# A selective-scan and mixture-of-experts kernel: the scan's input moved from PSUM to SBUF, 1+exp of the softplus moved from SBUF to PSUM, the freed bank used for the w3 projection

## Chip, cores and metric

The kernel runs on one core of a Trainium2 chip. The metric is the device time of one execution in microseconds. Five engines work in parallel, each through its own queue of instructions in order, and they meet only at semaphores: TensorE (PE in the profile; PEld is its weight load), VectorE (DVE), ScalarE (ACT), GpSimd (POOL) and SyncE (SP), which starts most of the DMAs. Data stands in SBUF, or in the eight banks of PSUM, into which PE writes its results.

## What is computed

One layer of an adaptive-norm block over x of shape (4, 1024, 128), in float32. `mod` is six vectors per batch row, made of the condition. First a Mamba-like branch, then a mixture of experts:

```
h = layernorm(x) * (1 + ca) + sa
xc = silu(causal_conv4(h) + conv_b)
dt = softplus(xc @ x_proj_dt_w.T @ dt_proj_w.T + dt_proj_b)
dA = exp(dt[..., None] * A);  dBx = dt[..., None] * B_ssm[:, :, None, :] * xc[..., None]
h_t = dA_t * h_(t-1) + dBx_t          # 128 channels, 16 states, along 1024 steps
y_t = sum over n of h_t * C_t;  x = x + ga * (y + D_param * xc)
h = layernorm(x) * (1 + cb) + sb
scores = softmax(h @ gate_w.T); the best 2 of 8 experts, by scores + gate_b
hid = silu((h @ w1 + b1) * (h @ w3 + b3))  # H = 176 per expert
out = x + gb * (sum over experts of weight * (hid @ w2 + b2) + shared expert)
```

## The kernel before

**Tiling.** The 4096 tokens are eight chunks of 512 (`NCH` = 8, `CH` = 512), two to a batch row. Channels lie on the 128 partitions, the 512 tokens of a chunk along the free axis, so that almost every large tile is 128x512 float32. A PSUM bank holds exactly one such tile, and all eight banks are in use: `u_bank`, `in_bank`, `x2_bank`, `p3_bank`, `p1_bank`, `r_bank`, `y_bank` and `misc`.

**Order.** Each engine runs the same loop over half-steps, 32 of them to a chunk (`HALF`). Tables (`PREP`, `SCAN`, `HEAD` and the lists `Z_AT`, `S_AT`, `G_AT`) say at which half-step each piece of work is issued on each engine. Three chunks are in work at once: chunk c is scanned, chunk c+1 is prepared (norm, convolution, step sizes), and chunk c-1 goes through router and experts. The tables order the work; when a piece really runs is settled by the semaphores.

**The scan (functions `state_input`, `scan_state`, `product`).** For each of the 16 states n of a chunk, DVE first multiplies u = dt * xc, which stands in `u_bank` (PSUM), by row n of B, which stands in SBUF (`b_all`, a ring of 6), into `in_bank` (line 1157). Then it runs the scan along the 512 tokens over `decay[:, n, :]` (SBUF, made by ACT as exp(dt * A_n), line 681) and `in_bank`, into `h_s`, a ring of 4 in SBUF (line 1168). POOL multiplies h_s by C (lines 556 and 561) and adds the products of a group of states (line 565); in the first chunk of each batch row it also copies the last column of each state into `carry` (line 547), from which the next chunk's scan starts. POOL's products have both inputs in SBUF. The scan of state n waits until POOL has multiplied state n-4 (`cmul`). PE adds the groups' sums into `x2_bank` (line 856).

**The step sizes (functions `softplus_ends`, `softplus_exp`, `step_miss`, `softplus_log`, `step_size`, `step_base`, `step_sum`).** softplus(z) is computed as max(z, 0) + log(1 + exp(-|z|)) with the rounding of 1 + exp taken care of. ACT reads z from `misc` (PSUM) into `z_abs` and `z_pos`, makes exp(-|z|) in place in `z_abs` (line 666) and `one_e` = 1 + exp in SBUF (line 668). DVE computes miss = (one_e - 1) - exp (line 1080), ACT the logarithm of one_e (line 673), and DVE (one_e > 1) * log into `misc` (line 1087). POOL subtracts miss from z_pos (line 569), DVE adds both into `dt_sb` (line 1095), and at the end of the chunk it makes u = dt * xc into `u_bank` (line 1101). That last instruction opens a new chunk's scan. Lines 1080, 1087 and 1101 each have two inputs in SBUF.

**The experts (functions `experts_in`, `u3_tile`, `hidden`, `silu_tile`, `weigh`).** The 8 x 176 hidden units and the 176 of the shared expert are 13 tiles a chunk. For each tile PE makes h @ w3 in `p3_bank` with three matmuls (lines 910, 911 and 914, since weights and inputs are split in a high and a low part), ACT adds the bias and saves it in SBUF as u3 (line 689), PE makes h @ w1 in `p1_bank` (lines 918 to 920), and DVE adds its bias and multiplies (line 1177). With one bank for w3, PE waits before each tile until ACT has read the tile before (`u3_done`). The product goes through silu on ACT (line 705) and is weighed on DVE (line 1186), or for three tiles a chunk on POOL (line 581); PE multiplies by w2 into `y_bank` (line 942).

**The norms.** POOL turns the moments that DVE has taken (lines 1049 and 1056) into scale and shift by eight small operations (lines 506 to 522), once per chunk for both norms.

Of the kernel before, what the change touches and what calls it, by code (L numbers as in the profile page):

```python
# [5 lines left out]
ALU = mybir.AluOpType  # L6
ACT = mybir.ActivationFunctionType
# [7 lines left out]
P = 128  # L15
CH = 512
SUB = CH // P
NB = 4
# [21 lines left out]
HRING = 4  # L40
# [34 lines left out]
            miss=23, log=24, base=24, l_zero=25, dt=26, decay_1=27, decay_2=28, decay_3=30, decay_4=30, decay_5=31)  # L75
# [11 lines left out]
            bias=30, out_1=43, out_sum=43, out_2=53)  # L87
LAST_HEAD = dict(route_exp=14, route_1=13, route_2=13, route_3=16, route_5=18, route_t=19, route_out=21, weight=21,
                 bias=20, out_1=39, out_sum=38, out_2=40)
# [140 lines left out]
def adaln_kernel(nc, x, conv_w, conv_b, xdt_w, dt_w, dt_b, b_w, c_w, a_log, d_par, gate_w, gate_b,  # L230
# [5 lines left out]
    with ExitStack() as ctx:  # L236
        def sb(name, shape, dt=F32):
            return ctx.enter_context(nc.sbuf_tensor(name, shape, dt))

        def bank(name):  # L240
            return ctx.enter_context(nc.psum_tensor(name, [P, CH], F32))
# [6 lines left out]
        w3_hi = sb("w3_hi", [P, HA], F32R)  # L248
        w3_lo = sb("w3_lo", [P, HA], F32R)
        w2_sb = sb("w2_sb", [P, JA, P])  # L250
        vec_rows = sb("vec_rows", [32, P])
        vec = sb("vec", [P, 32])
        B1, B3, CONVB, DPAR, DTB, SB2 = 0, JA, 2 * JA, 2 * JA + 1, 2 * JA + 2, 2 * JA + 3
# [3 lines left out]
        cond_act = sb("cond_act", [NB, P])  # L257
        cond_t = sb("cond_t", [P, NB])
# [20 lines left out]
        ident = sb("ident", [P, P])  # L279
# [16 lines left out]
        z_abs = sb("z_abs", [P, CH])  # L296
        z_pos = sb("z_pos", [P, CH])
        miss, l_one = [xn[:, i, :, :].rearrange("p s d -> p (s d)") for i in range(2)]
        dt_sb = sb("dt_sb", [P, CH])
        bc_rows = sb("bc_rows", [2 * NS, CH])  # L300
        b_all = sb("b_all", [P, BRING, CH])
        c_all = sb("c_all", [P, BRING, CH])
        decay = sb("decay", [P, NS, CH])
        h_s = sb("h_s", [P, HRING, CH])
# [10 lines left out]
        u3 = work[:, ZRING + SRING + GRING:, :]  # L315
# [4 lines left out]

        r_sb = sb("r_sb", [P, VRING, CH])
        x2 = sb("x2", [P, 2, CH])
        one_e = sb("one_e", [P, CH])
        v2 = sb("v2", [P, CH])
        h2_t = sb("h2_t", [P, CH])
        h2_m = z_pos
        h2_hi = sb("h2_hi", [P, 2, CH], F32R)
# [9 lines left out]
        rw_t = sb("rw_t", [3 * E, 2, CH], BF16)  # L337

        u_bank = bank("u_bank")
        in_bank = bank("in_bank")  # L340
        x2_bank = bank("x2_bank")
        p3_bank = bank("p3_bank")
        p1_bank = bank("p1_bank")
# [49 lines left out]
        def slot(k, n):  # L393
            return (NS * k + n) % BRING
# [215 lines left out]
        def _(act):  # L610
# [53 lines left out]
            def softplus_exp(k):  # L664
                act.wait_ge(zdt_abs, k + 1)
                act.activation(z_abs[:, :], z_abs[:, :], ACT.Exp, scale=-1.0).then_inc(eneg_ready, 1)
                act.wait_ge(eneg_ready, k + 1)
                act.activation(one_e[:, :], z_abs[:, :], ACT.Identity, bias=1.0).then_inc(eone_ready, 1)

            def softplus_log(k):  # L670
                load_table(ACT.Ln)
                act.wait_ge(eone_ready, k + 1)
                act.activation(l_one[:, :], one_e[:, :], ACT.Ln).then_inc(lone_ready, 1)

            def decays(k, first, end):
                if first == 0:
# [7 lines left out]
            def u3_tile(k, q):  # L684
                g, m, j = tile(k, q), width(q), ORDER[q]
                act.wait_ge(p3_ready, g + 1)
                if g >= 2:
                    act.wait_ge(z_done, g - 1)
                act.activation(u3[0:m, g % 2, :], p3_bank[0:m, :], ACT.Identity, bias=vec[0:m, B3 + j:B3 + j + 1])\  # L689
                   .then_inc(u3_done, 1)  # L690

            def silu_tile(k, q):
# [141 lines left out]
        def _(pe):  # L834
            pe.wait_ge(id_set, 1)
            pe.wait_ge(cond_ready, 1)
            pe.transpose(in_bank[:, 0:NB], cond_act[:, :], ident[0:NB, 0:NB]).then_inc(condT, 1)
            pe.wait_ge(pr_in, 16 * 3)
            pe.transpose(misc[:, 0:2 * NS + E], proj_rows[:, :], ident[0:2 * NS + E, 0:2 * NS + E]).then_inc(projT, 1)
            pe.wait_ge(condt_ready, 1)  # L840
# [62 lines left out]
            def experts_in(k, q):  # L903
                g, m, j = tile(k, q), width(q), ORDER[q]
                if q == 0:
                    pe.wait_ge(hi_ready, k + 1)
                if g:
                    pe.wait_ge(u3_done, g)
                cols = slice(j * P, j * P + m)
                pe.matmul(p3_bank[0:m, :], w3_hi[:, cols], h2_hi[:, k % 2, :], start=True, stop=False)  # L910
                pe.matmul(p3_bank[0:m, :], w3_lo[:, cols], h2_hi[:, k % 2, :], start=False, stop=False)  # L911
                if q == 0:
                    pe.wait_ge(lo_ready, k + 1)
                pe.matmul(p3_bank[0:m, :], w3_hi[:, cols], h2_lo[:, k % 2, :], start=False, stop=True)\  # L914
                  .then_inc(p3_ready, 1)
                if g:
                    pe.wait_ge(z_done, g)
                pe.matmul(p1_bank[0:m, :], w1_hi[:, cols], h2_hi[:, k % 2, :], start=True, stop=False)  # L918
                pe.matmul(p1_bank[0:m, :], w1_lo[:, cols], h2_hi[:, k % 2, :], start=False, stop=False)  # L919
                pe.matmul(p1_bank[0:m, :], w1_hi[:, cols], h2_lo[:, k % 2, :], start=False, stop=True)\  # L920
                  .then_inc(p1_ready, 1)
# [120 lines left out]
        def _(dve):  # L1042
# [19 lines left out]
            moments_end(0, 1)  # L1062

            dve.wait_ge(condT, 1)
            dve.tensor_copy(cond_t[:, :], in_bank[:, 0:NB]).then_inc(condt_ready, 1)
            dve.wait_ge(projT, 1)
            dve.tensor_copy(proj_t[:, :], misc[:, 0:2 * NS + E]).then_inc(proj_ready, 1)
            dve.wait_ge(mod_ps, 1)
# [8 lines left out]

            def step_miss(k):
                dve.wait_ge(eone_ready, k + 1)
                dve.scalar_tensor_tensor(miss[:, :], one_e[:, :], 1.0, z_abs[:, :], ALU.subtract, ALU.subtract)\  # L1080
                   .then_inc(miss_ready, 1)

            def step_size(k):
                dve.wait_ge(lone_ready, k + 1)
                dve.wait_ge(zdt_used, k + 1)
                dve.wait_ge(miss_ready, k + 1)
                dve.scalar_tensor_tensor(misc[:, :], one_e[:, :], 1.0, l_one[:, :], ALU.is_gt, ALU.mult)\
                   .then_inc(lzero_ready, 1)

            def step_sum(k):  # L1090
# [59 lines left out]
            def state_input(k, n):  # L1150
                if n == 0:
                    dve.wait_ge(u_ready, k + 1)
                if n % 2 == 0:
                    dve.wait_ge(b_in[slot(k, n) // 2], 16 * fills(k, n))
                if n or k:
                    dve.wait_ge(scan_done, NS * k + n)
                dve.tensor_tensor(in_bank[:, :], u_bank[:, :], b_all[:, slot(k, n), :], ALU.mult).then_inc(ub_done, 1)  # L1157

            def scan_state(k, n):
                dve.wait_ge(ub_done, NS * k + n + 1)  # L1160
                dve.wait_ge(decay_ready, NS * k + n + 1)
                if NS * k + n >= HRING:
                    dve.wait_ge(cmul, NS * k + n - HRING + 1)
                first = 0.0
                if k % PER:
                    dve.wait_ge(carry_done, NS * (k // PER) + n + 1)
                    first = carry[:, n:n + 1]
                dve.tensor_tensor_scan(h_s[:, n % HRING, :], decay[:, n, :], in_bank[:, :], first,  # L1168
                                       ALU.mult, ALU.add).then_inc(scan_done, 1)

            def hidden(k, q):
# [151 lines left out]
```

## Time and profile before

| | us |
|---|---|
| median of 3 runs | 539.54 (538.75 to 540.02) |
| the profiled execution | 538.67 |
| its span, first to last instruction | 536.9 |
| mean granted TensorE clock | 0.939 of full speed |

| engine | busy us | share of the span |
|---|---|---|
| PE | 466.6 | 87% |
| PEld (overlaps PE) | 268.5 | 50% |
| DVE | 433.7 | 81% |
| ACT | 382.7 | 71% |
| POOL | 358.3 | 67% |

The span has a front of 28 us, in which the first chunk is prepared, eight stretches in which DVE scans a chunk, and a tail of 72 us in which the last chunk goes through its experts. An average over these says little, so the profile is read by stretch. A line's mean duration can hide two kinds of instances, those that ran freely and those held up by something beside them; then single instances are read from the timeline. The end of an instruction in the records overlaps the start of the next one on its engine by about 0.1 us.

### The profile page before, as it was taken

Reading aid. Unit: us, or ns where it says so; the run is one execution under the profiler, and the core shown is the slowest. Engines: PE = TensorE matmul, PEld = TensorE weight load, DVE = VectorE, ACT = ScalarE, POOL = GpSimd, SP = SyncE. Lnnn points to the kernel's source line nnn. Section 1 sums busy time; section 2 is a strip of 40 time slices with the busy share of each in tenths; the row PEclk is TensorE's granted clock in tenths of the full one; section 3 lists DMA queues with packets and bytes.
Section 4 is the critical chain, followed back from the end, with each engine's and each line's share of the span. In section 5 each row is a group of like instructions: output and inputs, shape, how many; then the busy total and the mean of one; then the engine's idle time right before and its main releaser. Section 6 shows DMA issues by size and latency. Waiting matters only on the chain.

```text
span 536.9 us, 6709 instructions
## 1 busy us (share of the span) xinstructions
PE 466.6 (87%) x1786; PEld 268.5 (50%) x1786; DVE 433.7 (81%) x819; ACT 382.7 (71%) x639; POOL 358.3 (67%) x406
## 2 busy tenths in 40 slices
PE   3519658698999899989999999989998899999997
PEld 2217533464546544655456545654455546644453
DVE  2398898999889889989799989987899979745443
ACT  3596485977787877796779678887879754436542
POOL 2629979965897579767896589757986787411000
PEclk9959788998999899999999899989998979999999
DMA  7293595653355534542453535453445442000000
GB/s 201 61 317 107 195 333 185 206 181 123 123 180 183 178 123 130 206 162 95 158 180 125 190 120 179 158 176 118 157 162 150 162 139 79 20 2 0 20 1 20
DMA packets 32329, 75.26 MB, mean 140 GB/s; under 512 B 3268, under 2 KB 15508, under 8 KB 32292
## 3 DMA queue, kind: packets, MB, share of 16 engines
q1 hardware_dynamic: 31916, 74.81, 41.6%
q8 instruction: 14, 0.23, 0.2%
q14 instruction: 23, 0.19, 0.1%
q10 hardware_dynamic: 376, 0.03, 0.1%
HBM read 72.16 MB, written 2.62 MB: 139 GB/s over the span
## 4 chain that ended last, share of the span: by engine, by line
PE 45%; ACT 19%; issue 10%; DVE 9%; POOL 2%; DVEq 0%; ACTq 0%; POOLq 0%
PE y_bank L942 10%; ACT decay L681 10%; PE x_bank L856 5%; PE r_bank L930 4%; PE p_bank L918 4%; PE misc L869 3%; PE p_bank L910 3%; PE p_bank L920 3%; PE p_bank L919 3%; ACT work L689 3%; PE p_bank L914 3%; PE p_bank L911 3%; DVE in_bank L1157 2%; DVE work L1177 2%; DVE h_s L1168 2%
## 5 line engine op out<-in xcount | busy, mean ns | idle before, releaser
L942 PE MATMUL y_bank<-work,w_sb 128*128 128x512 f32 (+1 forms) x208 | 115.3, 643 | 0.0
L561 POOL TENSOR_TENSOR hc<-h_s,c_all 128x512 f32<-128x512 f32 x77 | 99.8, 1296 | 15.4 <-DVE h_s L1168 15.4
L565 POOL TENSOR_TENSOR acc<-acc,hc 128x512 f32<-128x512 f32 x77 | 98.3, 1277 | 6.0
L1177 DVE SCALAR_TENSOR_TENSOR work<-p_bank,vec,work 128x512 f32<-128x512 f32 (+1 forms) x104 | 76.9, 739 | 29.5 <-ACT work L689 27.9
L689 ACT ACTIVATE work<-p_bank,vec 128x512 f32<-128x512 f32 (+1 forms) x104 | 70.5, 678 | 36.5 <-PE p_bank L914 36.4
L1157 DVE TENSOR_TENSOR in_bank<-u_bank,b_all 128x512 f32<-128x512 f32 x128 | 88.6, 692 | 2.0
L681 ACT ACTIVATE decay<-dt_sb,a_neg 128x512 f32<-128x512 f32 x128 | 81.4, 712 | 7.4 <-DVE dt_sb L1095 7.3
L1168 DVE TENSOR_TENSOR_SCAN h_s<-decay,carry,in_bank 128x512 f32<-128x512 f32 x64 | 81.6, 1275 | 1.1
L705 ACT ACTIVATE work<-work 128x512 f32<-128x512 f32 (+1 forms) x104 | 62.6, 624 | 27.4 <-DVE work L1186 15.9
L1168 DVE TENSOR_TENSOR_SCAN h_s<-decay,in_bank 128x512 f32<-128x512 f32 x64 | 77.7, 1214 | 2.1 <-POOL acc L556 1.0
L556 POOL TENSOR_TENSOR acc<-h_s,c_all 128x512 f32<-128x512 f32 x51 | 65.1, 1277 | 17.4 <-DVE h_s L1168 12.2
L910 PE MATMUL p_bank<-h_hi,w_hi 128*128 128x512 f32 (+1 forms) x104 | 65.8, 633 | 6.9 <-ACT work L689 6.7
L1186 DVE TENSOR_TENSOR work<-r_bank,work 128x512 f32<-128x512 f32 x70 | 47.8, 683 | 23.9 <-PE r_bank L930 11.0
L856 PE MATMUL x_bank<-gate_diag,acc 128*128 128x128 f32 x408 | 57.0, 295 | 7.9 <-POOL acc L556 7.9
L856 PEld LDWEIGHTS x_bank<-gate_diag,acc 128*128 128x128 f32 x408 | 54.5, 208 | 17.7 <-POOL acc L556 9.1
L918 PE MATMUL p_bank<-h_hi,w_hi 128*128 128x512 f32 (+1 forms) x104 | 45.8, 440 | 7.4 <-DVE work L1177 6.7
L942 PEld LDWEIGHTS y_bank<-work,w_sb 128*128 128x128 f32 (+1 forms) x208 | 32.5, 190 | 25.5 <-issue 22.8
L920 PE MATMUL p_bank<-h_lo,w_hi 128*128 128x512 f32 (+1 forms) x104 | 43.0, 414 | 0.0
L914 PE MATMUL p_bank<-h_lo,w_hi 128*128 128x512 f32 (+1 forms) x104 | 42.8, 412 | 0.0
L919 PE MATMUL p_bank<-h_hi,w_lo 128*128 128x512 f32 (+1 forms) x104 | 42.8, 411 | 0.0
L911 PE MATMUL p_bank<-h_hi,w_lo 128*128 128x512 f32 (+1 forms) x104 | 42.1, 405 | 0.0
L910 PEld LDWEIGHTS p_bank<-h_hi,w_hi 128*128 128x128 f32 (+1 forms) x104 | 19.4, 187 | 41.5 <-issue 21.8
(156 smaller groups left out, 715.6 us busy)
## 6 DMA issues: line engine op xcount, KB each, us to landing
b_all<-bc_scratch SPq DMA_DIRECT2D x64, 512.0 KB, 4.4
c_all<-bc_scratch SPq DMA_DIRECT2D x64, 512.0 KB, 4.1
x_sb<-in_L_attn_x_dram SPq DMA_DIRECT2D x8, 256.0 KB, 4.5
out_dram<-v SPq DMA_DIRECT2D x8, 256.0 KB, 2.4
work<-in_L_ffn_w_dram SPq DMA_DIRECT2D x2, 704.0 KB, 5.2
w_sb<-in_L_ffn_w_dram SPq DMA_DIRECT2D x1, 704.0 KB, 8.0
bc_scratch<-bc_rows SPq DMA_DIRECT2D x8, 64.0 KB, 4.2
decay<-in_L_wmod_dram SPq DMA_DIRECT2D x1, 384.0 KB, 3.5
```

The costliest lines, as they stand in the source:

```text
L556: pool.tensor_tensor(a, h, c_all[:, slot(k, n), :], ALU.mult).then_inc(cmul, 1)
L561: pool.tensor_tensor(hc[:, t % 2, :], h, c_all[:, slot(k, n), :], ALU.mult).then_inc(cmul, 1)
L565: pool.tensor_tensor(a, a, hc[:, t % 2, :], ALU.add).then_inc(acc_step, 1)
L681: act.activation(decay[:, n, :], dt_sb[:, :], ACT.Exp, scale=a_neg[:, n:n + 1])\
L689: act.activation(u3[0:m, g % 2, :], p3_bank[0:m, :], ACT.Identity, bias=vec[0:m, B3 + j:B3 + j + 1])\
L856: mm = pe.matmul(to[:, s * P:(s + 1) * P], src[:, s * P:(s + 1) * P], diag, start=False, stop=last and s == SUB - 1)
L910: pe.matmul(p3_bank[0:m, :], w3_hi[:, cols], h2_hi[:, k % 2, :], start=True, stop=False)
L918: pe.matmul(p1_bank[0:m, :], w1_hi[:, cols], h2_hi[:, k % 2, :], start=True, stop=False)
L942: pe.matmul(y_bank[:, :], w2_sb[0:m, j, :], hg[0:m, slot_of(k, q), :], start=first, stop=last)\
L1157: dve.tensor_tensor(in_bank[:, :], u_bank[:, :], b_all[:, slot(k, n), :], ALU.mult).then_inc(ub_done, 1)
L1168: dve.tensor_tensor_scan(h_s[:, n % HRING, :], decay[:, n, :], in_bank[:, :], first, ALU.mult, ALU.add).then_inc(scan_done, 1)
L1177: dve.scalar_tensor_tensor(z_sb[0:m, g % ZRING, :], p1_bank[0:m, :], vec[0:m, B1 + j:B1 + j + 1], u3[0:m, g % 2, :], ALU.add, ALU.mult).th ...
```

## The change

Three buffers change places, and no instruction is added, removed or put elsewhere in the order of its engine.

- `in_bank` is no more. The product of line 1157 goes to `in_sb`, a new tile in SBUF, and the scan reads its second input from there, so that both of its tensor inputs are in SBUF.
- `one_e` in SBUF is no more. 1+exp is written to the bank `misc`, from which z has been read by then, and lines 1080, 673 and 1087 read it there. Line 1087 writes its result over it in place. The logarithm waits in addition for line 1080.
- The bank that is free becomes `q3_bank`. The w3 matmuls go to `p3_bank` and `q3_bank` by turns, and PE waits for ACT's reading of the tile before last, where it waited for that of the last.

```diff
+        in_sb = sb("in_sb", [P, CH])
-        one_e = sb("one_e", [P, CH])
-        in_bank = bank("in_bank")
+        q3_bank = bank("q3_bank")
...
-                act.activation(one_e[:, :], z_abs[:, :], ACT.Identity, bias=1.0).then_inc(eone_ready, 1)
+                act.activation(misc[:, :], z_abs[:, :], ACT.Identity, bias=1.0).then_inc(eone_ready, 1)
...
                 act.wait_ge(eone_ready, k + 1)
-                act.activation(l_one[:, :], one_e[:, :], ACT.Ln).then_inc(lone_ready, 1)
+                act.wait_ge(miss_ready, k + 1)
+                act.activation(l_one[:, :], misc[:, :], ACT.Ln).then_inc(lone_ready, 1)
...
-                act.activation(u3[0:m, g % 2, :], p3_bank[0:m, :], ACT.Identity, bias=vec[0:m, B3 + j:B3 + j + 1])\
+                act.activation(u3[0:m, g % 2, :], (p3_bank, q3_bank)[g % 2][0:m, :], ACT.Identity, bias=vec[0:m, B3 + j:B3 + j + 1])\
...
-                if g:
-                    pe.wait_ge(u3_done, g)
+                if g >= 2:
+                    pe.wait_ge(u3_done, g - 1)
+                p3 = (p3_bank, q3_bank)[g % 2]
                 cols = slice(j * P, j * P + m)
-                pe.matmul(p3_bank[0:m, :], w3_hi[:, cols], h2_hi[:, k % 2, :], start=True, stop=False)
+                pe.matmul(p3[0:m, :], w3_hi[:, cols], h2_hi[:, k % 2, :], start=True, stop=False)
...
                 dve.wait_ge(eone_ready, k + 1)
-                dve.scalar_tensor_tensor(miss[:, :], one_e[:, :], 1.0, z_abs[:, :], ALU.subtract, ALU.subtract)\
+                dve.scalar_tensor_tensor(miss[:, :], misc[:, :], 1.0, z_abs[:, :], ALU.subtract, ALU.subtract)\
                    .then_inc(miss_ready, 1)
...
                 dve.wait_ge(lone_ready, k + 1)
-                dve.wait_ge(zdt_used, k + 1)
                 dve.wait_ge(miss_ready, k + 1)
-                dve.scalar_tensor_tensor(misc[:, :], one_e[:, :], 1.0, l_one[:, :], ALU.is_gt, ALU.mult)\
+                dve.scalar_tensor_tensor(misc[:, :], misc[:, :], 1.0, l_one[:, :], ALU.is_gt, ALU.mult)\
                    .then_inc(lzero_ready, 1)
...
-                dve.tensor_tensor(in_bank[:, :], u_bank[:, :], b_all[:, slot(k, n), :], ALU.mult).then_inc(ub_done, 1)
+                dve.tensor_tensor(in_sb[:, :], u_bank[:, :], b_all[:, slot(k, n), :], ALU.mult).then_inc(ub_done, 1)
...
-                dve.tensor_tensor_scan(h_s[:, n % HRING, :], decay[:, n, :], in_bank[:, :], first,
+                dve.tensor_tensor_scan(h_s[:, n % HRING, :], decay[:, n, :], in_sb[:, :], first,
                                        ALU.mult, ALU.add).then_inc(scan_done, 1)
```

The other two w3 matmuls name `p3` in the same way, and a small transpose and its copy in the front use `q3_bank` where they used `in_bank`.

## Rows read from the trace of the kernel before

**Rows 1.** Page, busy time: us, share of the span, instructions.

```profile
PE 466.6 (87%) x1786; PEld 268.5 (50%) x1786; DVE 433.7 (81%) x819; ACT 382.7 (71%) x639; POOL 358.3 (67%) x406
```

**Rows 2.** Stretch, length, busy us of PE, PEld, DVE, ACT, POOL; clock, DMA.

```profile
28.40:70.90 42.50, 26.19 (x140) 20.48 (x141) 38.35 (x49) 30.66 (x50) 32.17 (x41) 0.77 0.58 212
70.90:119.70 48.80, 36.67 (x140) 22.68 (x139) 45.42 (x87) 36.74 (x60) 41.42 (x39) 0.86 0.67 228
...
177.40:235.10 57.70, 54.55 (x214) 31.23 (x213) 52.33 (x100) 46.53 (x78) 44.32 (x41) 0.97 0.48 157
235.10:293.10 58.00, 54.21 (x211) 31.00 (x210) 51.73 (x99) 46.97 (x81) 45.91 (x57) 0.97 0.45 156
...
408.90:465.20 56.30, 52.28 (x192) 28.54 (x191) 49.56 (x89) 35.03 (x57) 41.19 (x39) 0.91 0.35 117
465.20:536.90 71.70, 66.70 (x238) 34.27 (x236) 31.89 (x73) 32.51 (x56) 5.04 (x11) 1.00 0.04 12
```

**Rows 3.** DVE's groups by line and shape: busy, mean ns, idle before.

```profile
L1157 DVE TENSOR_TENSOR in_bank<-u_bank,b_all 128x512 f32<-128x512 f32 x128 | 88.6, 692 | 2.0
L1168 DVE TENSOR_TENSOR_SCAN h_s<-decay,carry,in_bank 128x512 f32<-128x512 f32 x64 | 81.6, 1275 | 1.1
L1168 DVE TENSOR_TENSOR_SCAN h_s<-decay,in_bank 128x512 f32<-128x512 f32 x64 | 77.7, 1214 | 2.1 <-POOL acc L556 1.0
L1177 DVE SCALAR_TENSOR_TENSOR work<-p_bank,vec,work 128x512 f32<-128x512 f32 x96 | 71.1, 740 | 26.5 <-ACT work L689 24.8 <-PE p_bank L920 1.1 <-ACT work L705 0.4
L1186 DVE TENSOR_TENSOR work<-r_bank,work 128x512 f32<-128x512 f32 x70 | 47.8, 683 | 23.9 <-PE r_bank L930 11.0 <-issue 10.2 <-ACT work L705 2.5
L1080 DVE SCALAR_TENSOR_TENSOR xn<-one_e,z_abs 128x512 f32<-128x512 f32 x8 | 11.5, 1438 | 7.0 <-ACT one_e L668 6.8
L1101 DVE TENSOR_TENSOR u_bank<-dt_sb,xc 128x512 f32<-128x512 f32 x8 | 8.7, 1093 | 0.0
L1087 DVE SCALAR_TENSOR_TENSOR misc<-one_e,xn 128x512 f32<-128x512 f32 x8 | 7.7, 962 | 1.3 <-ACT xn L673 1.3
...
L1095 DVE TENSOR_TENSOR dt_sb<-misc,z_pos 128x512 f32<-128x512 f32 x8 | 5.5, 683 | 2.0 <-POOL z_pos L569 1.9
```

**Rows 4.** Timeline, DVE beside POOL: start, length (us), engine, instruction, idle before.

```profile
69.13 0.18 POOL L547 COPY carry<-h_s 128x1 f32<-128x1 f32 x1 [0.68 <-DVE h_s L1168]
...
70.88 0.67 DVE L1101 TENSOR_TENSOR u_bank<-dt_sb,xc 128x512 f32<-128x512 f32 x1
71.09 0.50 POOL L547 COPY carry<-h_s 128x1 f32<-128x1 f32 x1 [0.56 <-DVE h_s L1168]
...
161.07 1.26 POOL L565 TENSOR_TENSOR acc<-acc,hc 128x512 f32<-128x512 f32 x1
161.24 1.65 DVE L1080 SCALAR_TENSOR_TENSOR xn<-one_e,z_abs 128x512 f32<-128x512 f32 x1
...
162.28 0.65 POOL L547 COPY carry<-h_s 128x1 f32<-128x1 f32 x1
...
218.54 1.28 POOL L565 TENSOR_TENSOR acc<-acc,hc 128x512 f32<-128x512 f32 x1
...
219.57 0.80 DVE L1080 SCALAR_TENSOR_TENSOR xn<-one_e,z_abs 128x512 f32<-128x512 f32 x1
...
219.78 1.72 POOL L561 TENSOR_TENSOR hc<-h_s,c_all 128x512 f32<-128x512 f32 x1
```

**Rows 5.** Timeline of DVE: three scans of the stretch from 177.4.

```profile
209.19 1.28 DVE L1168 TENSOR_TENSOR_SCAN h_s<-decay,carry,in_bank 128x512 f32<-128x512 f32 x1
...
211.75 1.28 DVE L1168 TENSOR_TENSOR_SCAN h_s<-decay,carry,in_bank 128x512 f32<-128x512 f32 x1
...
214.78 1.27 DVE L1168 TENSOR_TENSOR_SCAN h_s<-decay,carry,in_bank 128x512 f32<-128x512 f32 x1
```

**Rows 6.** Waits of the span: us in total, times, longest.

```profile
DVE work L1177 <- ACT work L689: 27.9, 23, 3.7
...
PE p_bank L910 <- ACT work L689: 6.7, 8, 1.0
```

More of the change, by code:

```diff
@@ L836, in _ @@
             pe.wait_ge(cond_ready, 1)
-            pe.transpose(in_bank[:, 0:NB], cond_act[:, :], ident[0:NB, 0:NB]).then_inc(condT, 1)
+            pe.transpose(q3_bank[:, 0:NB], cond_act[:, :], ident[0:NB, 0:NB]).then_inc(condT, 1)
             pe.wait_ge(pr_in, 16 * 3)
@@ L906, in experts_in @@
                     pe.wait_ge(hi_ready, k + 1)
-                if g:
-                    pe.wait_ge(u3_done, g)
+                if g >= 2:
+                    pe.wait_ge(u3_done, g - 1)
+                p3 = (p3_bank, q3_bank)[g % 2]
                 cols = slice(j * P, j * P + m)
-                pe.matmul(p3_bank[0:m, :], w3_hi[:, cols], h2_hi[:, k % 2, :], start=True, stop=False)
-                pe.matmul(p3_bank[0:m, :], w3_lo[:, cols], h2_hi[:, k % 2, :], start=False, stop=False)
+                pe.matmul(p3[0:m, :], w3_hi[:, cols], h2_hi[:, k % 2, :], start=True, stop=False)
+                pe.matmul(p3[0:m, :], w3_lo[:, cols], h2_hi[:, k % 2, :], start=False, stop=False)
                 if q == 0:
                     pe.wait_ge(lo_ready, k + 1)
-                pe.matmul(p3_bank[0:m, :], w3_hi[:, cols], h2_lo[:, k % 2, :], start=False, stop=True)\
+                pe.matmul(p3[0:m, :], w3_hi[:, cols], h2_lo[:, k % 2, :], start=False, stop=True)\
                   .then_inc(p3_ready, 1)
@@ L1064, in _ @@
             dve.wait_ge(condT, 1)
-            dve.tensor_copy(cond_t[:, :], in_bank[:, 0:NB]).then_inc(condt_ready, 1)
+            dve.tensor_copy(cond_t[:, :], q3_bank[:, 0:NB]).then_inc(condt_ready, 1)
             dve.wait_ge(projT, 1)
```

## The prediction

> **What bounds the kernel now.** I read the busy times first. TensorE (PE) is busy 87% of the span, VectorE (DVE) 81%, GpSimd (POOL) 67% [rows 1]: no engine is alone the bound, so I went on to stretches. I cut the span at the eight instructions of line 1101 that open a chunk, and read busy times between the cuts [rows 2]. There are five like stretches from 119.7 to 408.9 us, 289.2 us together, of which two stand in the rows (57.7 and 58.0 us); in each PE is busy 54 us, DVE 52 and POOL 44.3 or 45.9. All three are nearly full. What matters for this change: DVE and POOL work at the same time, and together they hold 96 to 98 us of work in 57.7.
>
> Then I read the lines of DVE by shape [rows 3]. The scan of line 1168 has one SBUF input (decay) and one PSUM input (in_bank), and takes 1.21 or 1.28 us, 128 times. Three lines stand out because they have two SBUF inputs of 128x512: 1080 (mean 1.44 us), 1087 (0.96) and 1101 (1.09). A DVE instruction of the same size with one PSUM input takes 0.68 to 0.69 us (1157, 1186, 1095). So I looked at those three one by one, with POOL's rows beside them [rows 4].
>
> At 161.24 line 1080 starts while POOL's line 565 runs (161.07 to 162.33). It ends at 162.89, 0.56 us after POOL's ending. POOL's next instruction, a copy of 128x1, begins at 162.28 and ends at 162.93, just after DVE's. At 70.88 DVE came first: line 1101 takes its plain 0.67 us, and POOL's copy beside it takes 0.50 us in place of the 0.18 at 69.13. At 219.57 line 1080 starts 0.25 us before the end of POOL's sum (218.54 + 1.28) and takes 0.80, ending again 0.55 us after it; POOL's next product, from 219.78, waits for that in turn and takes 1.72 us, ending 1.13 us after DVE. So in this kernel a DVE instruction with two SBUF inputs and a POOL instruction exclude one another, whoever is second waits for the whole of the first, in both directions. The chunks after repeat these patterns by turns, which is why the means of the three lines lie so far over 0.7. The Trainium skill, SBUF — State Buffer, section "Who interferes with whom", says the same: a VectorE instruction with two SBUF inputs contends with a GpSimd instruction that reads SBUF, and the second blocks fully. By that rule, the trace agrees.
>
> **The change part by part.**
>
> (a) Scan input in SBUF. The multiply of line 1157 now writes SBUF. It still reads u_bank in PSUM, so it has one SBUF input; writing to SBUF costs nothing by the rows: 1157 to PSUM 692 ns, 1186 to SBUF 683 ns [rows 3]. But the scan now has two SBUF inputs (decay and in_sb), and becomes an instruction of the kind above: 128 of them. Today they run beside POOL freely. The trace has no scan with two SBUF inputs; its price alone I take as unchanged, since 1101 takes 0.67 us alone against 0.68 for 1095 with a PSUM input [rows 3, 4]. 
>
> What exclusion costs: after a release DVE's work takes 0.12 us less than its row alone (0.56 against 0.68), so a scan holds POOL up for about 1.10 us (even chunks, 1.21) or 1.16 (odd ones, 1.28), 16 times a chunk: 17.6 or 18.6 us. In the stretch from 177.4 POOL needs 44.3 + 18.6 = 62.9 us, in the one from 235.1 it needs 45.9 + 17.6 = 63.5, against 57.7 and 58.0 now [rows 2]. POOL alone thus becomes longer than the stretch. Today POOL is idle 12 to 13.4 us of each (57.7 - 44.3), mostly waiting for a scan. How much of that idle survives is the open size. DVE's side: when POOL has work waiting, a scan finds POOL mid-operation. Take the rows of scans at 209.19, 211.75 and 214.78 [rows 5]: the next instruction starts 1.20 us after a scan's start, so DVE has 1.36 and 1.83 us of other work between them. POOL, released at the scan's end, puts in two products or sums of 1.25 us each (2.50), so the next scan waits 1.14 and 0.67 us. On the average over all gaps I take half a POOL operation, 0.64 us, 16 times: 10.2 us. DVE then needs 51.5 + 10.2, less 1 us from (b), plus such of its 5.4 us of idle as stay: 61 to 66 us. Both engines land at 61 to 64, each waits for the other (scan n cannot write h_s before POOL's product n-4), so I take 66 for each of these five stretches: +41 us over the 289.2 they take now.
>
> The others in the same way. Stretch 28.4 to 70.9 (42.5 us): POOL 32.2 + 17.6 = 49.8, less 1.3 us that POOL now loses to 1080, 1087 and 1101: I take 50, +7.5. Stretch 70.9 to 119.7 (48.8): POOL 41.4 + 18.6 = 60.0, I take 61, +12. Stretch 408.9 to 465.2 (56.3): 41.2 + 18.6 = 59.8, I take 62, +5.7. After 465.2 no scan runs [rows 2].
>
> (b) 1+exp in PSUM (bank misc). Lines 1080 and 1087 then have one SBUF input each and are free of POOL: 8 x (1.438 - 0.74) + 8 x (0.962 - 0.74) = 7.4 us less on DVE, 0.74 being line 1177, the same operation with a PSUM input [rows 3]. It is 0.9 us a chunk and is in the DVE sum above. The 1+exp (ACT) goes to PSUM instead of SBUF at about the same price. The logarithm now waits for line 1080. Behind it on ACT stand the table load for Exp and the decays of the next chunk. It costs nothing where ACT anyway waits for DVE's 1186, which is queued behind 1080 (219.57, then 220.29 in [rows 4]), and for the first chunks the load of the Ln table lies between (1.28 us against 0.7). If that cover goes, it is at most 0.7 us a chunk, and up to 1 in the range.
>
> (c) A second bank for the w3 projection. PE need not wait for ACT's line 689 of the tile before, only of the one two before. Direct PE idle on this is 6.7 us in all, and DVE waits 27.9 us for line 689, some of it begun by late w3 matmuls [rows 6]. While POOL and DVE set the pace these waits are not what ends a stretch, so I count nothing there. In the tail, 71.7 us with PE busy 66.7 [rows 2], I count 1.5 us gained, between 0 and 3.
>
> Sum: 7.5 + 12 + 41 + 5.7 - 1.5 = +64.7 us. The profiled execution is 538.67 us (span 536.9), which gives 603.4; the median of 539.54 gives **604 us**.
>
> Ends of the same mechanism. Low: POOL never idle, and the 0.12 us by which neighbours overlap won back on its side as well: 61 us a stretch (+16 for five), +3.5, +9, +2 and -3 for the others: +27.5, 567 us. High: POOL keeps most of its idle of 12 us, 74 us a stretch: +81, with +14, +16, +14: +125, 664 us.
>
> **The rivals.**
>
> Faster: the scan is not bound by the exclusion. For it: the trace has only a TENSOR_TENSOR and a SCALAR_TENSOR_TENSOR with two SBUF inputs, no scan, and a scan takes 1.21 us for 512 columns where those take 0.68, so it reads its second input at about half the rate and might let POOL in between. Against it: when POOL is held up, it is for the whole instruction, never for a part of its columns, and two different operations behave alike, which speaks for the inputs as the cause and not the operation. It decides if a scan beside a running POOL product still takes 1.28. Then only (b) and (c) stay: PE is idle 3.2 to 3.8 us in a stretch of 57.7 and is the next bound, so at most 3.5 x 5 of the 27.9 + 6.7 + 7.4 us come back, some in the other stretches: 517 to 537, I would say 527.
>
> Hidden: the exclusion is there, but the idle of POOL swallows it. Against it: 17.6 + 45 us of POOL's own is over 57.7 in every middle stretch, so this can't be whole; it is the low end, 567 to 580. To come within 0.2% of no change the scans would have to hold POOL for under 0.8 us each.
>
> Worse: DVE and POOL lock step. Each POOL chain that DVE waits for (the eight small operations of the norm, the base of the softplus) is cut into by scans, PE gets x2 and h2 later, its clock is granted lower in the emptier stretches (0.77 where it is busy 62%, 0.97 where 94% [rows 2]), and the idle of today stays: 640 to 664.
>
> **How the numbers follow.** The forecast (exclusion, 580 to 640) 0.66; hidden in good part (567 to 580) 0.08; lock step (over 640) 0.13; scan free of the exclusion 0.12, nearly all of it faster; exactly balanced 0.01. Leaving out the free scan (0.12) and half of what is above 640 gives a range of 570 to 652. A difference under about 0.2% (1.1 us) is what a measurement of this kernel cannot tell from none; faster by more 0.11, within it 0.02, slower 0.87.
>
> **What would show it.** Right: scans of line 1168 (1169 after) between 1.2 and 2.6 us, mean near 1.8, those that start in a POOL operation ending 1.1 us after it; POOL's busy time up by some 50 us or more at the same instruction count, its products 1.3 to 2.4 us; stretches of 61 to 68 us; lines 1080 and 1087 down to 0.74; the stretch after the last scan about as long as now. Wrong: scans still at 1.21 and 1.28 with POOL running beside them, or products at 1.28. PE's waits for ACT on the first w3 matmul should go to nearly nothing in either case; if the total falls, (c) is what did it.

## The result and the profile after

The changed kernel takes 589.17 us (median of 4 runs, 588.16 to 589.85) where the kernel before took 539.16 in the same runs: the ratio is 1.0922, with a 95% interval of 1.0906 to 1.0939. The forecast was 604, with a range of 570 to 652. The way, the cause and most of the size came as forecast; the rise is 50 us where 64.7 was worked out.

Busy times of the page after, to be laid beside [rows 1]:

```profile
span 587.0 us, 6717 instructions
PE 483.1 (82%) x1786; PEld 271.0 (46%) x1786; DVE 471.3 (80%) x819; ACT 382.4 (65%) x639; POOL 436.2 (74%) x406
```

With the same number of instructions POOL is busy 78 us more and DVE 38 us more. An instruction that waits for the other engine inside its execution counts as busy, so this is not more work but longer instructions. DVE's groups show which, beside [rows 3] (line numbers have moved on by one or two):

```profile
L1169 DVE TENSOR_TENSOR_SCAN h_s<-decay,in_sb 128x512 f32<-128x512 f32 x64 | 108.2, 1691 | 2.9 <-POOL acc L556 1.8
L1169 DVE TENSOR_TENSOR_SCAN h_s<-decay,carry,in_sb 128x512 f32<-128x512 f32 x64 | 101.0, 1579 | 1.1
L1158 DVE TENSOR_TENSOR in_sb<-u_bank,b_all 128x512 f32<-128x512 f32 x128 | 87.3, 682 | 2.0
...
L1102 DVE TENSOR_TENSOR u_bank<-dt_sb,xc 128x512 f32<-128x512 f32 x8 | 5.6, 700 | 0.0
...
L1082 DVE SCALAR_TENSOR_TENSOR xn<-misc,z_abs 128x512 f32<-128x512 f32 x8 | 5.5, 683 | 11.2 <-ACT misc L668 11.2
L1088 DVE SCALAR_TENSOR_TENSOR misc<-misc,xn 128x512 f32<-128x512 f32 x8 | 5.4, 671 | 1.3 <-ACT xn L674 1.3
```

The scans went from 1214 and 1275 ns to 1691 and 1579. Two of the three lines that were slow before are now at their plain price because they lost one SBUF input: 1080 (now 1082) went from 1438 to 683 and 1087 (now 1088) from 962 to 671. Line 1101 (now 1102) kept both, and still fell from 1093 to 700. It still runs into POOL in six of the eight chunks and ends 0.56 us after POOL's operation, as before. But it now starts 0.14 to 0.15 us before that operation's end, where it started 0.5 or 0.9 us before it. One of the six:

```profile
197.94 2.07 POOL L565 TENSOR_TENSOR acc<-acc,hc 128x512 f32<-128x512 f32 x1
...
199.86 0.71 DVE L1102 TENSOR_TENSOR u_bank<-dt_sb,xc 128x512 f32<-128x512 f32 x1
```

The product of line 1158 costs the same into SBUF (682) as it did into PSUM (692).

A stretch of the timeline after, DVE beside POOL (start, length, engine, instruction), to be laid beside [rows 4]:

```profile
219.80 1.29 POOL L561 TENSOR_TENSOR hc<-h_s,c_all 128x512 f32<-128x512 f32 x1
...
220.34 1.83 DVE L1169 TENSOR_TENSOR_SCAN h_s<-decay,carry,in_sb 128x512 f32<-128x512 f32 x1
...
221.17 2.06 POOL L565 TENSOR_TENSOR acc<-acc,hc 128x512 f32<-128x512 f32 x1
...
225.68 1.28 DVE L1169 TENSOR_TENSOR_SCAN h_s<-decay,carry,in_sb 128x512 f32<-128x512 f32 x1
...
225.85 2.19 POOL L581 TENSOR_TENSOR work<-r_sb,work 128x512 f32<-128x512 f32 x1
```

The scan at 220.34 starts inside POOL's product, which ends at 221.09, and ends at 222.17: 1.08 us after the release. POOL's sum of 221.17 then waits for the scan and ends at 223.23, 1.06 us after it. At 225.68 the scan finds POOL free and takes its plain 1.28; POOL's product at 225.85 takes 2.19 and ends 1.08 us after the scan. Of the 128 scans 93 start inside an instruction of POOL, more than 0.15 us before its end, and 91 of these end 1.08 or 1.09 us after it (the two others run beside POOL's power operation, of which more below); 63 large instructions of POOL that waited for a scan end 1.06 to 1.09 us after that scan. This is exclusion, in both directions, for an operation (the scan) that the trace before had not shown with two SBUF inputs. The Trainium skill, SBUF — State Buffer, "Who interferes with whom", forecasts this; the trace agrees in 91 cases of 93.

The stretches between the openings of the chunks, after (length, busy us of PE, PEld, DVE, ACT and POOL; granted clock), beside [rows 2]:

```profile
27.90:79.20 51.30, 29.40 (x142) 23.13 (x143) 44.30 (x49) 32.55 (x53) 39.15 (x41) 0.73 0.56 185
79.20:135.20 56.00, 38.31 (x134) 23.10 (x132) 49.99 (x87) 36.51 (x59) 49.48 (x38) 0.83 0.56 191
135.20:199.90 64.70, 58.64 (x210) 31.50 (x210) 57.12 (x100) 47.00 (x81) 56.13 (x56) 0.92 0.39 128
199.90:263.30 63.40, 56.42 (x210) 30.53 (x210) 55.42 (x99) 45.94 (x77) 54.61 (x42) 0.97 0.43 143
263.30:328.20 64.90, 57.40 (x210) 31.82 (x210) 56.61 (x99) 47.48 (x82) 56.31 (x56) 0.95 0.41 139
328.20:391.40 63.20, 55.05 (x210) 29.88 (x210) 55.72 (x99) 45.99 (x77) 54.62 (x42) 1.00 0.42 139
391.40:454.40 63.00, 54.70 (x210) 30.04 (x210) 57.19 (x92) 47.44 (x82) 55.51 (x56) 1.00 0.43 139
```

| stretch | before | after | change | forecast |
|---|---|---|---|---|
| front | 28.4 | 27.9 | -0.5 | 0 |
| chunk 0 scanned | 42.5 | 51.3 | +8.8 | +7.5 |
| chunk 1 | 48.8 | 56.0 | +7.2 | +12 |
| chunks 2 to 6 | 289.2 | 319.2 | +30.0 | +41 |
| chunk 7 (to the last scan's end, 465.2 and 513.8) | 56.3 | 59.4 | +3.1 | +5.7 |
| tail | 71.7 | 73.2 | +1.5 | -1.5 |

### The profile page after: what moved, and what is told of

It is laid out like the page before. It is cut to its first block and busy times, and to the rows that moved or that the text cites. A ratio compares the mean times of both kernels' runs of the same rounds, so it can differ in the third digit from the quotient of the medians.

```text
span 587.0 us, 6717 instructions
## 1 busy us (share of the span) xinstructions
PE 483.1 (82%) x1786; PEld 271.0 (46%) x1786; DVE 471.3 (80%) x819; ACT 382.4 (65%) x639; POOL 436.2 (74%) x406
## 5 line engine op out<-in xcount | busy, mean ns | idle before, releaser
L565 POOL TENSOR_TENSOR acc<-acc,hc 128x512 f32<-128x512 f32 x77 | 129.9, 1687 | 6.0
L1169 DVE TENSOR_TENSOR_SCAN h_s<-decay,in_sb 128x512 f32<-128x512 f32 x64 | 108.2, 1691 | 2.9 <-POOL acc L556 1.8
L1169 DVE TENSOR_TENSOR_SCAN h_s<-decay,carry,in_sb 128x512 f32<-128x512 f32 x64 | 101.0, 1579 | 1.1
L1158 DVE TENSOR_TENSOR in_sb<-u_bank,b_all 128x512 f32<-128x512 f32 x128 | 87.3, 682 | 2.0
L920 PE MATMUL p_bank<-h_hi,w_hi 128*128 128x512 f32 (+1 forms) x104 | 48.2, 463 | 33.4 <-DVE work L1178 32.9
L690 ACT ACTIVATE work<-q_bank,vec 128x512 f32<-128x512 f32 (+1 forms) x52 | 35.1, 675 | 16.9 <-PE q_bank L916 16.9
L690 ACT ACTIVATE work<-p_bank,vec 128x512 f32<-128x512 f32 (+1 forms) x52 | 35.1, 675 | 16.2 <-PE p_bank L916 16.2
L547 POOL COPY carry<-h_s 128x1 f32<-128x1 f32 x64 | 24.2, 378 | 24.9 <-DVE h_s L1169 24.9
L922 PE MATMUL p_bank<-h_lo,w_hi 128*128 128x512 f32 (+1 forms) x104 | 42.5, 409 | 0.0
L921 PE MATMUL p_bank<-h_hi,w_lo 128*128 128x512 f32 (+1 forms) x104 | 42.4, 408 | 0.0
L932 PE MATMUL r_bank<-rw_t,sel_expert 24*128 24x512 bf16 x88 | 35.4, 402 | 2.9 <-DVE work L1187 1.9
```

The source lines that it names most:

```text
L565: pool.tensor_tensor(a, a, hc[:, t % 2, :], ALU.add).then_inc(acc_step, 1)
L690: act.activation(u3[0:m, g % 2, :], (p3_bank, q3_bank)[g % 2][0:m, :], ACT.Identity, bias=vec[0:m, B3 + j:B3 + j + 1])\
L1158: dve.tensor_tensor(in_sb[:, :], u_bank[:, :], b_all[:, slot(k, n), :], ALU.mult).then_inc(ub_done, 1)
```

## Experiments

The theory: a scan with two SBUF inputs and an instruction of POOL exclude one another, and this alone makes the loss. The rivals: the scan is slow by itself with both inputs in SBUF; the new wait of the logarithm, or the other parts, cost something or win something back; and, inside the theory, whether it is the time of exclusion that counts or only how often the two meet. Runs with one edit each were timed in three rounds against the kernel before, which took 538.86 to 539.49 us beside them.

**1+exp to PSUM alone.** The kernel before, with only this part of the change:

```diff
-                act.activation(one_e[:, :], z_abs[:, :], ACT.Identity, bias=1.0).then_inc(eone_ready, 1)
+                act.activation(misc[:, :], z_abs[:, :], ACT.Identity, bias=1.0).then_inc(eone_ready, 1)
...
+                act.wait_ge(miss_ready, k + 1)
-                act.activation(l_one[:, :], one_e[:, :], ACT.Ln).then_inc(lone_ready, 1)
+                act.activation(l_one[:, :], misc[:, :], ACT.Ln).then_inc(lone_ready, 1)
```

and the same in lines 1080 and 1087.

> Only 1+exp moves to PSUM (misc); the scan's input stays in its bank, the w3 projection keeps one bank. Theory (exclusion of POOL and DVE instructions with two SBUF inputs): lines 1080 and 1087 fall from 1.44 and 0.96 us to 0.68 to 0.74, POOL's copies beside them fall back to 0.18; DVE has 7 us less, of which PE's pace lets half or less through: 533 to 538 us. Rival (the logarithm's new wait for line 1080 costs something on ScalarE): 540 to 545 us.

Measured: 534.06 us, ratio 0.9912 (0.989 to 0.9934). DVE's groups of this run:

```profile
L1086 DVE SCALAR_TENSOR_TENSOR misc<-misc,xn 128x512 f32<-128x512 f32 x8 | 5.4, 677 | 1.3 <-ACT xn L673 1.3
...
L1080 DVE SCALAR_TENSOR_TENSOR xn<-misc,z_abs 128x512 f32<-128x512 f32 x8 | 5.4, 672 | 6.7 <-ACT misc L667 6.6
```

This part is a gain of 5.4 us by itself, and the logarithm's new wait does not take it back: ScalarE waits for line 1080 once in this run, for 1.0 us.

**The change without its second bank.**

```diff
-                if g >= 2:
-                    pe.wait_ge(u3_done, g - 1)
-                p3 = (p3_bank, q3_bank)[g % 2]
+                if g:
+                    pe.wait_ge(u3_done, g)
+                p3 = p3_bank
```

> The changed kernel with one bank for w3 again (PE waits for ScalarE's reading of the tile before). Theory (GpSimd's own work plus the scans that exclude it set the length of each stretch): the second bank hides nothing there, 588 to 592 us. Rival (the second bank won back part of the loss): 595 to 605 us. With the run of 1+exp alone the difference gives the price of the scan's move by itself: theory +50 to +56 us.

Measured: 589.45 us, ratio 1.0931 (1.0911 to 1.0951), against 1.0922 (1.0906 to 1.0939) with two banks: the second bank is worth nothing that can be measured. The scan's move by itself then costs 589.45 - 534.06 = 55.4 us. The waits show what became of PE's waits for w3. First this run, then the changed kernel (us in total, times, longest; 912 is the first w3 matmul, 920 the first w1 matmul of a tile):

```profile
PEld p_bank L912 <- ACT work L690: 27.6, 36, 1.9
...
PE p_bank L920 <- DVE work L1178: 23.0, 31, 2.7
...
PE p_bank L912 <- ACT work L690: 6.0, 9, 1.1
```

```profile
PE p_bank L920 <- DVE work L1178: 32.9, 40, 3.1
...
PEld p_bank L912 <- ACT work L690: 2.4, 4, 0.8
...
PEld q_bank L912 <- ACT work L690: 1.4, 2, 0.8
```

With two banks PE's own wait of 6.0 us for ScalarE's reading is gone, and its wait for DVE's reading of `p1_bank`, a few instructions later, is 9.9 us longer (23.0 to 32.9). PE only arrives earlier at the next closed door.

**POOL's products on 32 of 512 columns**, on the kernel before and on the changed kernel. Both leave out the sum over the states for fifteen sixteenths of the columns:

```diff
-                    pool.tensor_tensor(a, h, c_all[:, slot(k, n), :], ALU.mult).then_inc(cmul, 1)
+                    pool.tensor_tensor(a[:, 0:32], h[:, 0:32], c_all[:, slot(k, n), 0:32], ALU.mult).then_inc(cmul, 1)
```

(and so for `hc` and for the sum).

> The kernel before, with GpSimd's products and sums of the scan on 32 of their 512 columns (the output is not the reference's; acc is zeroed once at the start). It is the base for the next run. Expected: GpSimd's 205 operations fall from 1.28 to about 0.2 us, the waits of the scan for it are gone, PE and DVE set the pace: 525 to 538 us.

> The changed kernel, with GpSimd's products and sums on 32 of 512 columns, as in the run before (the output is not the reference's). Theory (exclusion): nearly nothing is left to exclude, the scans take 1.21 to 1.35 us on the mean, and the time is that of the run before within 1%, 520 to 542 us. Rival (a scan with two SBUF inputs is slow by itself, or the other waits of the change cost the time): scans still at 1.6 us, and the run stays 40 to 50 us above its base.

Measured: 533.38 us on the kernel before (ratio 0.9888, 0.9866 to 0.9911) and 544.46 on the changed one (1.0112, 1.0078 to 1.0146). The loss falls from 50 us to 11. So four fifths of it is made by POOL's products and sums being long, and nothing in the scan or in the other waits of the change. The scans of the changed kernel in this run:

```profile
L1170 DVE TENSOR_TENSOR_SCAN h_s<-decay,in_sb 128x512 f32<-128x512 f32 x64 | 86.7, 1355 | 1.3 <-POOL acc L557 0.2
L1170 DVE TENSOR_TENSOR_SCAN h_s<-decay,carry,in_sb 128x512 f32<-128x512 f32 x64 | 83.0, 1297 | 1.1
```

They are at 1355 and 1297, near their plain 1214 and 1275, which refutes a scan that is slow by itself. The 544.46 lies 2.5 us above the upper end of what was expected, and 2% above its base where 1% was expected. The scans are still longer by 10.4 us in all ((1355 - 1214) x 64 + (1297 - 1275) x 64 ns), because they run into POOL's other instructions. Of these 10.4 us, 5.8 are two scans of chunk 0 behind POOL's making of `w_lo`, and 3.3 are the scans behind products for expert tiles. One of the two:

```profile
45.77 3.54 POOL L588 TENSOR_TENSOR w_lo<-work 128x1584 fp32r<-128x1584 f32 x1
46.38 4.01 DVE L1170 TENSOR_TENSOR_SCAN h_s<-decay,in_sb 128x512 f32<-128x512 f32 x1
```

The scan ends 1.08 us after an operation nearly three times as long. Busy time of one engine is not time of the kernel, so how much of the 11 us these scans make is not shown. POOL's small operations of the norm are held up by scans as well: ScalarE's waits for their result are 24.2 us in this run and 25.3 in the changed kernel, against 11.8 in the kernel before, with long products or short ones.

```profile
ACT xn L621 <- POOL shift L523: 24.2, 8, 5.4
```

**Three expert tiles a chunk taken off POOL**, on the changed kernel and on the kernel before. DVE weighs them instead:

```diff
-POOLED = (5, 7, 9)
+POOLED = ()
```

> The changed kernel, with the three expert tiles a chunk that GpSimd weighs given back to VectorE (line 581 gone, 18 times; 18 more of VectorE's 0.68 us; ScalarE saves 18 copies). Theory (the shared port sets the length: GpSimd's work plus scans): 3 x 1.28 = 3.9 us less of port time a stretch in six stretches, at most 23 us, against 2 us more of VectorE work a stretch: 568 to 582 us. Rival (VectorE's own load and its waits set the length): 589 to 602 us.

> The same edit on the kernel before, as its base. There GpSimd has 12 us of idle a stretch and excludes nothing but three instructions a chunk, so taking work off it brings nothing and VectorE's 2 us a stretch show: 540 to 550 us.

Measured: the changed kernel falls from 589.17 to 572.26 us (ratios to before 1.0922 and 1.0606), the kernel before to 533.41 (0.9891, 0.9867 to 0.9914). On the changed kernel it is as the theory had it: DVE has more work, and all is faster by 17 us. On the kernel before the expectation was wrong: 540 to 550 had been expected, and it won 5.5 us. The trace of that run has DVE's slower groups unchanged (line 1101 at 1.10 us) and its stretches of chunks 2 to 6 shorter by 3.3 us in all; which of the three things that the edit removes (POOL's product, ScalarE's copy of the weights, PE's wait for that copy) does it was not separated. Beyond that common 5.5 the changed kernel gains 11.4 us more. Two of its stretches in this run:

```profile
197.60:257.50 59.90, 54.50 (x210) 29.95 (x210) 56.77 (x102) 44.66 (x74) 50.99 (x39) 1.00 0.47 151
257.50:319.20 61.70, 54.77 (x210) 29.88 (x210) 57.61 (x103) 45.92 (x79) 52.90 (x53) 1.00 0.43 146
```

59.9 and 61.7 us, where the changed kernel has 63.4 and 64.9, with DVE busier by 1.0 to 1.4 and POOL by 3.4 to 3.6 less.

**The other operand in SBUF: u there, the scan's input in its bank.**

```diff
-        in_sb = sb("in_sb", [P, CH])
+        u_sb = sb("u_sb", [P, CH])
-        u_bank = bank("u_bank")
+        in_bank = bank("in_bank")
...
-                dve.tensor_tensor(in_sb[:, :], u_bank[:, :], b_all[:, slot(k, n), :], ALU.mult).then_inc(ub_done, 1)
+                dve.tensor_tensor(in_bank[:, :], u_sb[:, :], b_all[:, slot(k, n), :], ALU.mult).then_inc(ub_done, 1)
```

> The changed kernel, with the other operand moved: u = dt*x in SBUF, the scan's input back in a PSUM bank. Now line 1157 has two SBUF inputs (u, B) and the scan one. The same number of instructions exclude GpSimd (128), each for 0.56 us in place of 1.08. Theory (port time): 45.1 + 16 x 0.56 = 54.1 us a middle stretch, under the 57.8 of before, so the port does not bind; what stays is VectorE waiting for the rest of a GpSimd operation, up to 8 us a stretch, against 1 us gained from 1+exp: 542 to 562 us. Rival (what counts is how often one finds the other in its way, not for how long): 580 to 592 us.

Measured: 562.19 us, ratio 1.0417 (1.0381 to 1.0454), 0.2 us above the theory's range and far under the rival's. DVE's groups:

```profile
L1158 DVE TENSOR_TENSOR in_bank<-u_sb,b_all 128x512 f32<-128x512 f32 x128 | 143.0, 1117 | 2.0
L1169 DVE TENSOR_TENSOR_SCAN h_s<-decay,carry,in_bank 128x512 f32<-128x512 f32 x64 | 81.6, 1274 | 1.1
L1169 DVE TENSOR_TENSOR_SCAN h_s<-decay,in_bank 128x512 f32<-128x512 f32 x64 | 77.7, 1214 | 1.1
```

The scans are exactly at their old price, and line 1158 takes the waits: 1117 against 690. DVE is held up even longer in total (128 x 0.43 = 55 us, against 50 us in the changed kernel), yet the kernel is 27 us faster. What differs is POOL: the sum over its instructions of what each takes above the shortest of its line is 53 us here and 92 us in the changed kernel (15 in the kernel before). So how often the two meet does not decide alone: the number of exclusive instructions is the same, and they are shorter. That the length acts through POOL's waits fits these sums, but no run separates it from the place of DVE's wait, which here comes before the product and not before the scan.

**Both in SBUF**, u and the scan's input (with a z ring of 7 for space):

```diff
+        u_sb = sb("u_sb", [P, CH])
-        u_bank = bank("u_bank")
...
-                dve.tensor_tensor(in_sb[:, :], u_bank[:, :], b_all[:, slot(k, n), :], ALU.mult).then_inc(ub_done, 1)
+                dve.tensor_tensor(in_sb[:, :], u_sb[:, :], b_all[:, slot(k, n), :], ALU.mult).then_inc(ub_done, 1)
```

> The changed kernel with u in SBUF too, so that both line 1157 and the scan have two SBUF inputs (z ring of 7 in place of 8 for space). Theory (port time): 45.1 + 16 x (1.08 + 0.05) + 16 x 0.56 = 72.2 us for a middle stretch, 361 us for the five that take 319 now, and some 8 us more in each of the other three: 635 to 665 us. Rival (VectorE and GpSimd are already alternating, more exclusive instructions change little): under 615 us.

Measured: 646.97 us, ratio 1.1989 (1.1943 to 1.2036), inside the theory's range. Two middle stretches of it:

```profile
222.00:292.40 70.40, 61.06 (x210) 33.64 (x210) 64.69 (x99) 45.87 (x77) 60.08 (x42) 0.88 0.38 126
292.40:363.80 71.40, 57.87 (x210) 31.68 (x210) 64.47 (x99) 47.60 (x82) 61.51 (x56) 0.95 0.38 128
```

The five middle stretches are 352 us in all, where 361 was worked out as the least that the exclusion leaves possible. A bound that is undercut is wrong: the next section says by what.

**What is worth keeping**: 1+exp in PSUM and no tile on POOL, on the kernel before, without the scan's move.

> The two edits that paid by themselves together, without the scan's move: 1+exp in PSUM (-5 us alone) and no expert tile weighed on GpSimd (-5 us alone), scan input in its bank, one bank for w3. If they act on different waits: 528 to 530 us. If both act on the same one (VectorE's instructions held by GpSimd, or ScalarE's copies): 531 to 534 us.

Measured: 529.33 us, ratio 0.9806 (0.9777 to 0.9834). The two gains add up, and this version beats both kernels.

**The second bank where POOL is short.**

> The changed kernel with GpSimd's products and sums on 32 of 512 columns, and in addition one bank for w3 (the output is not the reference's). With nearly nothing to exclude, is the second bank worth something? If PE's waits for ScalarE's reading are then on the path: 547 to 552 us, 3 to 8 more than with two banks (544.5). If p1's single bank (PE waits for VectorE's line 1178) takes their place anyway: 543 to 546 us.

Measured: 544.66 us with one bank, against 544.46 with two (the same computation left out as above). Single runs with one bank spread from 541.5 to 549.3, so a gain of 1 or 2 us could hide here; the 3 to 8 us of the other case are not there. The waits move as in the pair above. One bank first, then two (913 and 921 are the first w3 and the first w1 matmul of these two):

```profile
PE p_bank L913 <- ACT work L691: 7.6, 10, 1.2
PE p_bank L921 <- DVE work L1179: 2.5, 5, 0.9
```

```profile
PE p_bank L921 <- DVE work L1179: 12.6, 18, 1.7
```

PE's own wait of 7.6 us for ScalarE is gone, and its wait for DVE's reading of `p1_bank` is 10.1 us longer. By both pairs `p1_bank` is the nearer limit. Whether a second w3 bank would pay in the kernel before was not tried; it has no bank free.

## Why the prediction came out as it did

**The cause was right.** The scans wait for POOL and POOL for the scans, as read from single instances of three other lines. The rival of a scan free of this fell: 91 scans end 1.08 or 1.09 us after the operation that they had run into. One thing was said too broadly, that whoever is second waits for the whole of the first: POOL's power operation does not hold up a scan (below).

**(a), the term for the five middle stretches, was too large**: 66 us each by the forecast, 63.8 measured, which is 11 of the 14.7 us by which the sum is too high. The working had two errors against one another.
- The least that POOL and the scans need was given as 62.9 us for the stretch of chunk 3: POOL's busy time plus 16 scans. That counts too much, since a record of POOL's is longer than the time in which it excludes: 1.23 us from start to start when it runs alone (its record is 1.26 to 1.28), and 1.07 after a scan's release, so each of up to 16 handovers saves 0.16 to 0.2 us (some 3 us a stretch). And not all of POOL's work excludes: its power operation of 1.67 us lets a scan through.

```profile
88.78 1.67 POOL L508 TENSOR_TENSOR r<-ve,half 128x8 f32<-128x8 f32 x1
90.53 0.20 POOL L510 TENSOR_TENSOR nt<-r 128x8 f32<-128x8 f32 x1
...
91.67 1.19 POOL L521 TENSOR_SCALAR rstd<-nrstd 128x8 f32<-128x8 f32 x1
```

```profile
89.41 1.28 DVE L1169 TENSOR_TENSOR_SCAN h_s<-decay,carry,in_sb 128x512 f32<-128x512 f32 x1
...
91.53 1.28 DVE L1169 TENSOR_TENSOR_SCAN h_s<-decay,carry,in_sb 128x512 f32<-128x512 f32 x1
```

  The scan at 89.41 runs at its plain 1.28 inside POOL's power operation, where the small operation at 91.67 waits for the next scan (1.19 in place of 0.25). The trace has one more such case: the scan at 40.77, started 0.66 us into a power operation of 1.04 us, takes its plain 1.22. With both corrections, an estimate from these rows, the least is 44.3 - 3 - 1.7 + 17.3 = 57 us for chunk 3.
- The waits on both sides were put at 3 us over that bound. Over the corrected one they are 6 to 7 us (63.4 - 57). DVE is busy 55.4 of the 63.4 and POOL 54.6, so neither is full, and each waits for the other at times. The forecast's 66 was near because the two errors, 5.9 us too much in the bound and some 3 too little in the waits, cancel in part; that much of it is luck.

**DVE's waits were put too large.** The forecast put half an operation of POOL, 0.64 us, on each scan. Measured on the mean of the 128: 1.635 - 1.245 = 0.39 us, since 35 of the scans find POOL free or all but free and a scan that waits is 0.12 to 0.2 us shorter afterwards. That 0.39 is 50 us in total, where 0.64 would be 82; the sum rested on the larger of two engines' loads, so the error did not go through in full. It is a term that was too large by two thirds.

**Chunk 1: +12 by the forecast, +7.2 measured.** It was taken as POOL's 41.4 + 18.6 = 60.0 us at least; 56.0 is under that bound, the same error. **Chunk 0 and chunk 7**: +7.5 against +8.8, and +5.7 against +3.1.

**(b) was sized well on DVE and left without a price of its own.** The forecast: lines 1080 and 1087 take 7.4 us less together. Measured: 1438 + 962 - 683 - 671 = 1.05 us a chunk, 8.4 us. Alone it is worth 5.4 us. The cover for the logarithm's wait was read from line 1186 at 220.29, which is not among [rows 4]; it is in the trace before:

```profile
220.29 0.68 DVE L1186 TENSOR_TENSOR work<-r_bank,work 128x512 f32<-128x512 f32 x1
```

The cover held in the run of (b) alone, but for one wait of 1.0 us. In the changed kernel, ScalarE's logarithm does wait for DVE:

```profile
ACT xn L674 <- DVE xn L1082: 7.9, 2, 6.8
```

Two waits, the one of 6.8 us for the step sizes of chunk 1, where line 1082 stands in DVE's queue behind scans that POOL has held up. What it costs there was not tried.

**(c) at nothing was right in the stretches, and its 1.5 us in the tail were not there.** In both pairs of runs with one bank and two the medians differ by 0.3 us or less. The tail grew by 1.5 us, and in every trace its length goes with the granted clock. The tail of the changed kernel, of the same with one bank, and of the kernel before with POOL's short products (one bank as well):

```profile
513.80:587.00 73.20, 67.68 (x238) 35.38 (x236) 31.93 (x73) 32.51 (x56) 6.04 (x11) 0.98 0.04 11
```

```profile
515.90:587.60 71.70, 66.70 (x238) 34.30 (x236) 31.91 (x73) 32.51 (x56) 6.04 (x11) 1.00 0.04 12
```

```profile
458.00:531.20 73.20, 68.19 (x238) 35.15 (x236) 31.94 (x74) 32.52 (x56) 3.98 (x10) 0.97 0.04 11
```

At a granted clock of 1.00 the tail takes 71.7 us, as in the kernel before, and at 0.97 or 0.98 it takes 73.2, with one bank or two; the run with u in SBUF, two banks, has 1.00 and 71.8. Of the five traces with two banks three have the lower clock there, of the seven with one bank one. So the bank by itself does not settle it; whether it has a part, and why the clock was granted lower, is not shown.

**The signs given for it.** Scans between 1.2 and 2.6 us with a mean near 1.8: the mean is 1.635, and two scans of chunk 0, behind POOL's making of `w_lo`, take 3.19 and 3.60. POOL busier by 50 us or more: 78. Stretches of 61 to 68: 63.0 to 64.9. Lines 1080 and 1087 at 0.74: 0.68 and 0.67. PE's waits for the first w3 matmul nearly gone: yes. The tail about as long: 73.2 against 71.7.

## What to carry to other kernels

Before a tile moves from PSUM to SBUF, look at every VectorE instruction that reads it: where it becomes the second SBUF input, the instruction and GpSimd's instructions take turns. GpSimd's load then grows by the length of that instruction times its number, 17.3 us a chunk here, even if GpSimd looks idle by a third; what the kernel loses is less than that sum and is read by stretch (55 us here for eight chunks). Read it the other way too: to take one of two SBUF inputs away from lines 1080 and 1087, 16 instructions, was worth 5.4 us. And before a second buffer is given to a wait, look at the next wait of the same engine: here PE's wait only moved by three matmuls.

## What the runs showed of the hardware

- The exclusion holds for the scan as for the other two operations, with the scan's 1.08 us after release. What it costs the one that waited is less than its plain record: 1.07 in place of 1.26 to 1.28 for POOL's 512 columns, 1.08 in place of 1.21 or 1.28 for the scan.
- It lasts as long as the other's record for POOL's products and sums, also for one of 3.54 us on 1584 columns (a scan ends 1.08 us after it). It does not for the power operation: in both cases in which a scan started well inside one (1.67 us on 8 columns, 1.04 on 4), the scan took its plain 1.28 and 1.22 us. A reading that fits is that only the time in which POOL reads or writes SBUF counts; that was not tested. Small operations of 0.2 to 0.25 us do wait up to a whole scan (line 506: median 1.05 us where it was 0.23).
- An instruction that waits inside its execution counts as busy: DVE and POOL show 38 and 78 us more of busy time, and no wait in the views of waits names the other engine for it.
